# Third step of the second pass quantized into the buffer of the selected weights, other order of its first steps, the weight scale spread two pairs later, other counts of unread products

## The chip, the cores and the metric

The kernel runs on one core of a Trainium2 chip. The metric is the device time of one execution in microseconds (us). The kernel before took 354.45 us (median of three runs, 354.33 to 355.01 us). One further execution was recorded by the profiler; its own time stands in the table below.

## The reference

x is (128, 64, 1024), float32. Every batch has one of 16 conditions, and each condition a 64x64 matrix. The result of the conditional product goes through a quantized linear layer of 1024 to 1024 and is added to x:

```python
y = jnp.einsum('bct,bcd->bdt', x, weights[condition])
input_scale  = jnp.maximum(jnp.max(jnp.abs(y)) / 448.0, 1e-12)
x_q = jnp.round(jnp.clip(y / input_scale, -448.0, 448.0))
weight_scale = jnp.maximum(jnp.max(jnp.abs(weight)) / 448.0, 1e-12)
weight_q = jnp.round(jnp.clip(weight / weight_scale, -448.0, 448.0))
out_q = jnp.einsum('bsi,oi->bso', x_q, weight_q)
result = x + out_q * (input_scale * weight_scale) + bias
```

Both scales are one number each, so no y can be quantized before every y has been computed.

## The kernel before, in words

Two batches make a pair: 128 rows of x (512 KB) with 1024 elements each. There are 64 pairs and two passes over them. Buffers in on-chip memory are a row of 49 slots of 512 KB and one more; eight slots take incoming x in turn (pair p in slot p modulo 8), the others hold y.

**Pass 1** (`y_of`, L347 to L361). For each pair PE multiplies eight blocks of 128x128 of x with the pair's block-diagonal matrix in `w_sel`, which GpSimd (POOL) fills with two copies of 64x64 (`select`, L293 to L308; four places, so a place is filled anew once the pair four before it is done). ScalarE (ACT) copies y from the accumulation memory into a slot (L437), VectorE (DVE) takes the largest absolute value of each row (`reduce_y`, L483). SyncE (SP) issues the load of pair p+8 when pair p is done (L224), the eight parts of the linear layer's weights between pairs 0 and 21 (L242), and stores of the 14 y that find no slot, called spilled (L229). DVE takes the maxima of the weight parts beside its own work (L492), and at pair 30 the maximum over them, `part_max` (L495). At pair `W_SCALE_AT` PE spreads it over the partitions (`spread_max`, L339), DVE makes the scale from it (`scales`, L469 to L474, called behind the maximum of pair `W_SCALE_AT - 1`), and POOL, which waits for the scale ahead of its selection for pair 36, rounds the weights two parts at a time (`round_w`, L312); DVE clips them (L501). The last three pairs, 61 to 63, are not copied: their y stays in accumulation memory (`IN_PSUM`).

**Between the passes** PE runs five unread products (`keep_busy`, L345), spreads the maximum over all y, runs eight more, and starts the second pass. The first step is rounded and clipped in three pieces (L448, L545). At the very beginning PE runs eight unread products as well (L367), until the first x is there.

**Pass 2** works on the pairs in the order of the list `order`; the n-th of them is called step n. Each step has five parts: ACT rounds y to integers into one of two buffers of `x_q` (`round_y`, L439 to L441, once the product two steps before is done), DVE clips them (`clip`, L523), PE makes 16 products of 128x512 (`product`, L381), DVE adds the bias to x (`add_bias`, L530) and then the scaled product (`finish`, L537), and SP stores the slot (`store`, L256). DVE's order is fixed: finish n, clip n+2, bias for n+1. The product of step n waits for finish n-2, whose half of the accumulation memory it takes, and for clip n.

x must be loaded again, into a slot that is free (`load_again`, L251; the slot is given by `x_slot2`): mostly the slot of the y that has just been rounded. Only the x of pairs 61 and 62 is still there at the beginning; that of pair 63 lay in the extra slot, which the bias takes. Spilled y come back into slots of stored results (`y_back`, L262). SP works its list strictly in order, so a wait in it holds up all that stands behind it.

Of the kernel before, what the change touches and what calls it, by code (L numbers as in the profile page):

```python
# [6 lines left out]
I16 = mybir.dt.int16  # L7
# [17 lines left out]
def adaln_ffn_kernel(nc: bass.Bass, x, cond, cond_w, ffn_wt, ffn_b, out):  # L25
# [30 lines left out]
    W_SCALE_AT = 32  # L56
# [42 lines left out]
    N_PSUM = len(IN_PSUM)  # L99
    N_X = N_PSUM - 1  # L100
    order = list(IN_PSUM) + list(range(PLACED, PAIRS - N_PSUM)) + kept + spilled
# [6 lines left out]
    def y_before(n):  # L108

        return n + 1 if n == N_X else n if n == N_X + 2 else n - 1  # L110

    def x_slot2(n):

        if n < N_X:
            return x_slot(order[n])
        if n >= LAST:
            return x_slot2(n - 16)
        if n in (N_X + 1, N_X + 3):
            return x_slot2((n - N_X) // 2)
        return y_slot2(y_before(n))  # L120
# [15 lines left out]
    with ExitStack() as ctx:  # L136
# [24 lines left out]
        cond_raw = consts[0:1, 2 * P:2 * P + B].bitcast(I32)  # L161

# [53 lines left out]
        def _(sp):  # L216
# [27 lines left out]
            def load_again(n):  # L244
                if n in (N_X + 1, N_X + 3):
                    sp.wait_ge(s_stored[(n - N_X) // 2], 16)
                elif n >= LAST:
                    sp.wait_ge(s_stored[n % RING], 16 * (n // RING - 1))
                else:
                    sp.wait_ge(s_round, y_before(n) + 1)  # L250
                sp.dma_start(slots[:, x_slot2(n), :], x_rows[order[n] * P:(order[n] + 1) * P, :]  # L251
                             ).then_inc(s_xback[n % RING], 16)
# [14 lines left out]
            sp.dma_start(bias, ffn_b.rearrange("(a o) -> a o", a=1).broadcast_to([P, O])).then_inc(s_bias, 16)  # L267
            for n in range(PAIRS - 1):
                if n == 2:
                    load_again(n + 2)  # L270
                if 2 <= n < PAIRS - 3:
                    load_again(n + 3)
                store(n)
                if n < 2:
                    load_again(N_X + n)
                for j in range(N_SPILL):
                    if after_store(j) == n - LAG:
                        y_back(j)
# [52 lines left out]
        def _(pe):  # L331
# [34 lines left out]
            for _ in range(8):  # L366
                pe.matmul(unread[:, 0:P], ones, ones, start=True, stop=True)  # L367
# [9 lines left out]
            keep_busy(8).then_inc(s_warm, 1)  # L377

            def product_half(buf, n, c):
                half_out = slice(n * BANK, (n + 1) * BANK)  # L380
                return pe.matmul(ps_o[:, buf, half_out], x_q[:, buf, c * P:(c + 1) * P].bitcast(F16),  # L381
                                 w_qt[:, c, half_out], start=(c == 0), stop=(c == TC - 1))
# [5 lines left out]
            def product(turn, r):  # L388
                product_waits(turn, r)
                for c in range(TC):  # L390
                    for n in range(HALVES):
                        last = product_half(r % 2, n, c)
                last.then_inc(s_main, 1)

            pe.wait_ge(s_warm, 1)
            for c in range(TC):
# [5 lines left out]
                for n in range(HALVES):  # L402
                    last = product_half(0, n, c)
            last.then_inc(s_main, 1)
            for r in range(1, RING):
                product(0, r)
            with pe.Fori(1, TURNS - 1) as turn:
                for r in range(RING):
                    product(turn, r)
            for r in range(RING - 1):  # L410
                product(TURNS - 1, r)
            product_waits(TURNS - 1, RING - 1)
            for c in range(TC):
                last = product_half((RING - 1) % 2, 0, c)
# [8 lines left out]
        def _(act):  # L423
# [15 lines left out]
            def round_y(n, y):  # L439
                act.wait_ge(s_main, n + 1)  # L440
                act.activation(x_q[:, n % 2, :], y, ACT.Copy, scale=scal[:, 1:2]).then_inc(s_round, 1)  # L441

            act.wait_ge(s_scal, 2)
            for n in range(PAIRS):
# [5 lines left out]
                elif n < N_PSUM:  # L450
# [8 lines left out]
        def _(dve):  # L459
# [61 lines left out]
            def clip(n):  # L521
                dve.wait_ge(s_round, n + 1)
                dve.tensor_scalar(x_q[:, n % 2, :].bitcast(F16), x_q[:, n % 2, :], -Q_MAX, Q_MAX, ALU.max, ALU.min  # L523
# [54 lines left out]
```

## Time and profile before

| | before |
|---|---|
| median of 3 runs | 354.45 us (354.33 to 355.01) |
| profiled execution | 357.19 us |
| its span | 355.4 us |
| TensorE (PE) busy | 347.1 us, 98% |
| VectorE (DVE) busy | 269.3 us, 76% |
| ScalarE (ACT) busy | 137.4 us, 39% |
| GpSimd (POOL) busy | 40.5 us, 11% |
| mean granted clock of PE | 0.994 |
| DMA, mean over the span | 337 GB/s |
| pass 1, first product to last | 5.75 to 123.57 us |
| pass 2, first product to last | 126.88 to 352.46 us |

The span is the recorded part of the execution; the profiled execution's own time is a little longer, and the timed runs were made without the profiler. All times below count from the span's start. The column of PE counts busy time by modelled ends, so back-to-back products show as one busy stretch, and 98% says where PE had work, not that it ran at full clock. A float32 product shows as two records.

### The profile page before, as it was taken

The numbers are of one execution on the slowest core, as the hardware profiler recorded it, in microseconds if no ns is written. First come the engines' busy times: TensorE is split into PE (matmuls) and PEld (weight loads), VectorE is DVE, ScalarE is ACT, GpSimd is POOL, SyncE is SP. The second block draws the span as 40 slices with busy tenths as digits, with TensorE's granted clock in tenths as the row PEclk, the third lists the DMA queues.
The fourth block names the chain that finished last, engine by engine and source line by source line (L and its number), as shares of the span: only waits on it lengthen the run. The fifth ranks groups of instructions, "written<-read, shape, count | busy, mean of one in ns | idle before, by whom it ended". The sixth has DMA issues, their size and how long they took to land.

```text
span 355.4 us, 5569 instructions
## 1 busy us (share of the span) xinstructions
PE 347.1 (98%) x2089; PEld 222.9 (63%) x2089; DVE 269.3 (76%) x288; ACT 137.4 (39%) x128; POOL 40.5 (11%) x144
## 2 busy tenths in 40 slices
PE   7999999999999998899999999999999999999996
PEld 7999999999999943344444444444444444444443
DVE  0566999768786863878778787877878787787876
ACT  1555555555555233132323333232333323233330
POOL 3222222255632000000000000000000000000000
PEclk9999999999999999899999999999999999999999
DMA  7999999999996227799999999999999999999884
GB/s 267 416 408 409 413 415 419 416 416 419 416 419 260 61 87 255 254 310 383 350 369 355 377 362 357 366 357 365 368 361 374 298 309 295 308 309 382 308 289 177
DMA packets 33428, 119.79 MB, mean 337 GB/s; under 512 B 3713, under 2 KB 3970, under 8 KB 33410
## 3 DMA queue, kind: packets, MB, share of 16 engines
q1 hardware_dynamic: 33408, 119.55, 91.1%
q8 instruction: 11, 0.18, 0.2%
q14 instruction: 7, 0.06, 0.0%
q10 hardware_dynamic: 2, 0.00, 0.0%
HBM read 78.64 MB, written 40.89 MB: 336 GB/s over the span
## 4 chain that ended last, share of the span: by engine, by line
PE 86%; DVE 10%; DMA 3%; ACT 1%; issue 0%; SPq 0%; DVEq 0%
PE ps_o L381 60%; PE ps_y L359 24%; DVE y_max L483 6%; DMA slots<-in_x 3%; DVE w_max L492 3%; PE ps_o L359 1%; DVE slots L537 0%; DVE slots L530 0%; ACT x_q L441 0%; PE ps_o L345 0%; ACT slots L437 0%; PE ps_o L339 0%; PE ps_y L418 0%; PE ps_o L418 0%; ACT x_q L448 0%
## 5 line engine op out<-in xcount | busy, mean ns | idle before, releaser
L381 PE MATMUL ps_o<-w_qt,x_q 128*128 128x512 f16 x1016 | 221.2, 381 | 2.7 <-DVE x_q L523 2.7
L381 PEld LDWEIGHTS ps_o<-w_qt,x_q 128*128 128x128 f16 x1016 | 99.6, 98 | 124.2 <-DVE slots L537 3.1
L441 ACT ACTIVATE x_q<-slots,scal 128x1024 int16<-128x1024 f32 x61 | 70.1, 1148 | 145.1 <-PE ps_o L381 145.1
L359 PE MATMUL ps_y<-w_sel,slots 128*128 128x128 f32 x1008 | 115.2, 278 | 0.9 <-DMA slots<-in_x 0.9
L359 PEld LDWEIGHTS ps_y<-w_sel,slots 128*128 128x128 f32 x1008 | 114.9, 195 | 1.1 <-issue 1.1
L537 DVE SCALAR_TENSOR_TENSOR slots<-ps_o,scal,slots 128x1024 f32<-128x1024 f32 (+1 forms) x65 | 82.1, 1263 | 41.9 <-PE ps_o L381 41.5
L483 DVE TENSOR_REDUCE y_max<-slots 128x1 f32<-128x1024 f32 x61 | 74.2, 1220 | 31.6 <-ACT slots L437 31.3
L437 ACT ACTIVATE slots<-ps_y 128x1024 f32<-128x1024 f32 x61 | 62.5, 1024 | 54.1 <-PE ps_y L359 53.3
L530 DVE TENSOR_TENSOR slots<-slots 128x1024 f32<-128x1024 f32 x64 | 77.9, 1219 | 5.3 <-DMA slots<-in_x 5.3
L305 POOL COPY w_sel<-slots 64x64 f32 x128 | 30.2, 236 | 75.0 <-PE ps_y L359 69.1
L523 DVE TENSOR_SCALAR x_q<-x_q 128x1024 f16<-128x1024 int16 x63 | 26.4, 419 | 0.7 <-ACT x_q L441 0.7
L492 DVE TENSOR_REDUCE w_max<-slots 128x1 f32<-128x1024 f32 x8 | 9.7, 1210 | 0.0
L312 POOL TENSOR_SCALAR w_qt<-slots,scal 128x1024 int16<-128x1024 f32 x8 | 9.1, 1139 | 0.8
L367 PE MATMUL ps_o<-x_q 128*128 128x128 f32 x16 | 3.8, 430 | 1.1 <-DVE x_q L476 1.1
L367 PEld LDWEIGHTS ps_o<-x_q 128*128 128x128 f32 x16 | 3.5, 330 | 1.1 <-DVE x_q L476 1.1
L448 ACT ACTIVATE x_q<-ps_o,scal 128x128 int16<-128x128 f32 (+2 forms) x3 | 1.4, 542 | 6.6 <-DVE scal L474 6.6
L501 DVE TENSOR_SCALAR w_qt<-w_qt 128x1024 f16<-128x1024 int16 x8 | 3.5, 437 | 0.0
L345 PE MATMUL ps_o<-w_qt 128*128 128x512 f16 x13 | 3.1, 379 | 0.0
L441 ACT ACTIVATE x_q<-ps_y,scal 128x1024 int16<-128x1024 f32 x2 | 2.2, 1118 | 2.3 <-PE ps_o L381 2.3
L345 PEld LDWEIGHTS ps_o<-w_qt 128*128 128x128 f16 x13 | 1.3, 98 | 1.1
L359 PE MATMUL ps_o<-w_sel,slots 128*128 128x128 f32 x16 | 1.9, 275 | 0.0
L359 PEld LDWEIGHTS ps_o<-w_sel,slots 128*128 128x128 f32 x16 | 1.9, 192 | 0.0
(28 smaller groups left out, 15.0 us busy)
## 6 DMA issues: line engine op xcount, KB each, us to landing
slots<-in_x SPq DMA_DIRECT2D x124, 512.0 KB, 6.6
out<-slots SPq DMA_DIRECT2D x63, 512.0 KB, 6.4
y_dram<-slots SPq DMA_DIRECT2D x14, 512.0 KB, 9.9
slots<-y_dram SPq DMA_DIRECT2D x14, 512.0 KB, 7.4
slots<-in_ffn_wt SPq DMA_DIRECT2D x8, 512.0 KB, 8.9
slots<-in_x SPq DMA_DIRECT2D x4, 256.0 KB, 3.9
slots<-in_cond_w SPq DMA_DIRECT2D x1, 512.0 KB, 3.8
slots<-in_ffn_b SPq DMA_DIRECT2D x1, 512.0 KB, 3.7
```

Of the source, the lines that this page charges most:

```text
L305: last = pool.tensor_copy(w_sel[h * C:(h + 1) * C, q, h * D:(h + 1) * D], w_all[h * C:(h + 1) * C, bass.ds(idx[2 * (q % 2) + h], 1), :] .r ...
L312: pool.tensor_scalar(w_int(c), w_raw(c), scal[:, 0:1], 0.0, ALU.mult, ALU.add).then_inc(s_wint, 1)
L359: last = pe.matmul(y_at(p)[:, c * P:(c + 1) * P], slots[:, x_slot(p), c * P:(c + 1) * P], w_sel[:, p % SELS, :], start=True, stop=True)
L367: pe.matmul(unread[:, 0:P], ones, ones, start=True, stop=True)
L381: return pe.matmul(ps_o[:, buf, half_out], x_q[:, buf, c * P:(c + 1) * P].bitcast(F16), w_qt[:, c, half_out], start=(c == 0), stop=(c == T ...
L437: act.activation(slots[:, slot, :], ps_y[:, p % 2, :], ACT.Copy).then_inc(s_ycopy, 1)
L441: act.activation(x_q[:, n % 2, :], y, ACT.Copy, scale=scal[:, 1:2]).then_inc(s_round, 1)
L483: dve.tensor_reduce(y_max[:, p:p + 1], y, axis=AX_X, op=ALU.max, apply_absolute_value=True).then_inc(s_yred, 1)
L492: link(dve.tensor_reduce(w_max[:, c:c + 1], w_raw(c), axis=AX_X, op=ALU.max, apply_absolute_value=True))
L523: dve.tensor_scalar(x_q[:, n % 2, :].bitcast(F16), x_q[:, n % 2, :], -Q_MAX, Q_MAX, ALU.max, ALU.min).then_inc(s_xq, 1)
L530: dve.tensor_tensor(xn, xn, bias, ALU.add).then_inc(s_biased, 1)
L537: dve.scalar_tensor_tensor(xn, product, scal[:, 2:3], xn, ALU.mult, ALU.add).then_inc(s_fin, 1)
```

## The change

Four things. In the second pass pair 55 becomes step 2 and pair 63 step 3 (before, 63 was step 2 and 55 step 3). Step 2 (`AHEAD`) is rounded and clipped in the place of `w_sel`, which has the size of one buffer of `x_q`, and its rounding waits for no product. The loads of x for the first steps follow from this: step 2 is loaded into its own y's slot after its rounding, steps 3 and 4 into the slots of results 0 and 1 once these are stored, and from step 5 on as before. Third, `W_SCALE_AT` goes from 32 to 34. Fourth, ten unread products stand at the beginning in place of eight, and six behind the second spreading in place of eight.

```diff
-    W_SCALE_AT = 32
+    W_SCALE_AT = 34
...
-    N_PSUM = len(IN_PSUM)
-    N_X = N_PSUM - 1
-    order = list(IN_PSUM) + list(range(PLACED, PAIRS - N_PSUM)) + kept + spilled
+    N_X = 2
+    AHEAD = 2
+    order = [PAIRS - 3, PAIRS - 2, PLACED, PAIRS - 1] + list(range(PLACED + 1, PAIRS - len(IN_PSUM))) + kept + spilled
...
     def y_before(n):
-        return n + 1 if n == N_X else n if n == N_X + 2 else n - 1
+        return n if n == AHEAD else n - 1
+
+    def result_before(n):
+        return n - 3 if AHEAD < n <= AHEAD + 2 else n - 16 if n >= LAST else None
 
     def x_slot2(n):
         if n < N_X:
             return x_slot(order[n])
-        if n >= LAST:
-            return x_slot2(n - 16)
-        if n in (N_X + 1, N_X + 3):
-            return x_slot2((n - N_X) // 2)
-        return y_slot2(y_before(n))
+        return y_slot2(y_before(n)) if result_before(n) is None else x_slot2(result_before(n))
...
+        x_q_ahead = w_sel[:, :, :].rearrange("p q d -> p (q d)").bitcast(I16)
+
+        def x_q_of(n):
+            return x_q_ahead if n == AHEAD else x_q[:, n % 2, :]
...
             def load_again(n):
-                if n in (N_X + 1, N_X + 3):
-                    sp.wait_ge(s_stored[(n - N_X) // 2], 16)
-                elif n >= LAST:
-                    sp.wait_ge(s_stored[n % RING], 16 * (n // RING - 1))
+                m = result_before(n)
+                if m is None:
+                    sp.wait_ge(s_round, y_before(n) + 1)
                 else:
-                    sp.wait_ge(s_round, y_before(n) + 1)
+                    sp.wait_ge(s_stored[m % RING], 16 * (m // RING + 1))
...
+            load_again(AHEAD)
             for n in range(PAIRS - 1):
-                if n == 2:
-                    load_again(n + 2)
-                if 2 <= n < PAIRS - 3:
+                if AHEAD <= n < PAIRS - 3:
                     load_again(n + 3)
                 store(n)
-                if n < 2:
-                    load_again(N_X + n)
+                if n < AHEAD:
+                    load_again(n + 3)
...
-            for _ in range(8):
+            for _ in range(10):
                 pe.matmul(unread[:, 0:P], ones, ones, start=True, stop=True)
...
-            keep_busy(8).then_inc(s_warm, 1)
+            keep_busy(6).then_inc(s_warm, 1)
...
             def round_y(n, y):
-                act.wait_ge(s_main, n + 1)
-                act.activation(x_q[:, n % 2, :], y, ACT.Copy, scale=scal[:, 1:2]).then_inc(s_round, 1)
+                if n != AHEAD:
+                    act.wait_ge(s_main, n + 1)
+                act.activation(x_q_of(n), y, ACT.Copy, scale=scal[:, 1:2]).then_inc(s_round, 1)
...
             def clip(n):
                 dve.wait_ge(s_round, n + 1)
-                dve.tensor_scalar(x_q[:, n % 2, :].bitcast(F16), x_q[:, n % 2, :], -Q_MAX, Q_MAX, ALU.max, ALU.min
+                dve.tensor_scalar(x_q_of(n).bitcast(F16), x_q_of(n), -Q_MAX, Q_MAX, ALU.max, ALU.min
                                   ).then_inc(s_xq, 1)
```

The products of step 2 read their stationary operand through the same `x_q_of`.

SP's list at the beginning of the second pass, before; `out_ready` is a finished step, `y_rounded` a rounded one, `out_stored0` the landing of the store of step 0:

```order
L267 DMA slots<-in_ffn_b 128x1024 [waits y_done]
L256 DMA out<-slots 128x1024 [waits out_ready]
L251 DMA slots<-in_x 128x1024 [waits y_rounded]
L256 DMA out<-slots 128x1024 [waits out_ready]
L251 DMA slots<-in_x 128x1024 [waits out_stored0]
L251 DMA slots<-in_x 128x1024 [waits y_rounded]
L251 DMA slots<-in_x 128x1024 [waits out_stored1]
L256 DMA out<-slots 128x1024 [waits out_ready]
L251 DMA slots<-in_x 128x1024 [waits y_rounded]
```

And the same place after the change:

```order
L272 DMA slots<-in_ffn_b 128x1024 [waits y_done]
L256 DMA slots<-in_x 128x1024 [waits y_rounded]
L261 DMA out<-slots 128x1024 [waits out_ready]
L256 DMA slots<-in_x 128x1024 [waits out_stored0]
L261 DMA out<-slots 128x1024 [waits out_ready]
L256 DMA slots<-in_x 128x1024 [waits out_stored1]
L256 DMA slots<-in_x 128x1024 [waits y_rounded]
L261 DMA out<-slots 128x1024 [waits out_ready]
L256 DMA slots<-in_x 128x1024 [waits y_rounded]
```

The load of step 2 moved ahead of the first store; the loads of steps 3, 4 and 5 follow, of which those of 3 and 4 now wait for stores 0 and 1, where before those of 3 and 5 did.

ACT's list around the start of the second pass, before (`product_done` counts finished products):

```order
L448 ACTIVATE x_q<-ps_o,scal 128x128 [waits scales_ready]
L448 ACTIVATE x_q<-ps_o,scal 128x256
L448 ACTIVATE x_q<-ps_o,scal 128x640
L441 ACTIVATE x_q<-ps_y,scal 128x1024 [waits product_done] x2
L441 ACTIVATE x_q<-slots,scal 128x1024 [waits product_done] x47
```

And after:

```order
L453 ACTIVATE x_q<-ps_o,scal 128x128 [waits scales_ready]
L453 ACTIVATE x_q<-ps_o,scal 128x256
L453 ACTIVATE x_q<-ps_o,scal 128x640
L446 ACTIVATE x_q<-ps_y,scal 128x1024 [waits product_done]
L446 ACTIVATE w_sel<-slots,scal 128x1024
L446 ACTIVATE x_q<-ps_y,scal 128x1024 [waits product_done]
L446 ACTIVATE x_q<-slots,scal 128x1024 [waits product_done] x46
```

The rounding from a slot into `w_sel` stands between the two from accumulation memory, with no wait of its own.

PE's list around the spreading of the weights' maximum, before (pairs 31, then 32 and 33):

```order
L359 MATMUL ps_y<-w_sel,slots 128x128 [waits x_loaded7,y_copied,w_sel_ready]
L359 MATMUL ps_y<-w_sel,slots 128x128 x7
L339 MATMUL ps_o<-x_q,part_max 128x128 [waits max_of_each_partition]
L359 MATMUL ps_y<-w_sel,slots 128x128 [waits x_loaded0,y_copied,w_sel_ready]
L359 MATMUL ps_y<-w_sel,slots 128x128 x7
L359 MATMUL ps_y<-w_sel,slots 128x128 [waits x_loaded1,y_copied,w_sel_ready]
L359 MATMUL ps_y<-w_sel,slots 128x128 x7
```

And after, from the same pair on:

```order
L363 MATMUL ps_y<-w_sel,slots 128x128 [waits x_loaded7,y_copied,w_sel_ready]
L363 MATMUL ps_y<-w_sel,slots 128x128 x7
L363 MATMUL ps_y<-w_sel,slots 128x128 [waits x_loaded0,y_copied,w_sel_ready]
L363 MATMUL ps_y<-w_sel,slots 128x128 x7
L363 MATMUL ps_y<-w_sel,slots 128x128 [waits x_loaded1,y_copied,w_sel_ready]
L363 MATMUL ps_y<-w_sel,slots 128x128 x7
L343 MATMUL ps_o<-x_q,part_max 128x128 [waits max_of_each_partition]
```

The spreading moved from behind pair 31 to behind pair 33.

## Rows read from the trace of the kernel before

**Rows 1.** Chain that ended last, in order of time: start us, us, what
```profile
1.23 4.39 DMA slots<-in_x
...
65.78 0.08 DVE part_max L495
...
66.39 51.81 PE ps_y L359 x464
...
134.00 1.16 ACT x_q L441
135.17 5.23 DMA slots<-in_x
140.43 1.24 DVE slots L530
...
143.52 207.18 PE ps_o L381 x952
```
**Rows 2.** Timeline, 127 to 149 us: start us, us, engine, line, [idle before <-releaser]
```profile
127.14 1.12 ACT L441 ACTIVATE x_q<-ps_y,scal 128x1024 int16<-128x1024 f32 x1
...
131.86 0.34 SPq L256 DMA_DIRECT2D out<-slots  x1
...
135.54 0.43 SPq L256 DMA_DIRECT2D out<-slots  x1
...
137.45 1.15 ACT L441 ACTIVATE x_q<-slots,scal 128x1024 int16<-128x1024 f32 x1 [2.31 <-PE ps_o L381]
...
140.91 1.15 ACT L441 ACTIVATE x_q<-slots,scal 128x1024 int16<-128x1024 f32 x1 [2.31 <-PE ps_o L381]
...
148.72 1.15 ACT L441 ACTIVATE x_q<-slots,scal 128x1024 int16<-128x1024 f32 x1 [6.67 <-PE ps_o L381]
```
**Rows 3.** One stretch: us, busy of PE, PEld, DVE, ACT, POOL, PEclk, DMA, GB/s
```profile
144.00:146.00 2.00, 2.00 (x6) 0.66 (x5) 1.90 (x2) 0.00 (x0) 0.00 (x0) 0.50 0.71 215
```
**Rows 4.** Timeline of PE, beginning of the span
```profile
1.13 3.76 PE L367 MATMUL ps_o<-x_q 128*128 128x128 f32 x16 [1.13 <-DVE x_q L476]
5.75 59.51 PE L359 MATMUL ps_y<-w_sel,slots 128*128 128x128 f32 x512 [0.86 <-DMA slots<-in_x]
```
**Rows 5.** Stretches of pass 1, same columns as rows 3
```profile
5.75:10.10 4.35, 4.35 (x20) 4.35 (x21) 0.00 (x0) 0.57 (x1) 1.43 (x7) 1.00 0.98 396
12.00:20.00 8.00, 8.00 (x74) 8.00 (x74) 4.98 (x5) 4.82 (x5) 2.15 (x10) 1.00 1.02 411
30.00:64.00 34.00, 34.00 (x307) 34.00 (x307) 31.45 (x28) 19.53 (x20) 8.88 (x39) 1.00 1.03 415
```
**Rows 6.** Issues between 130 and 150 us: stores (L256), then loads (L251)
```profile
DMA to landing us min/median/max: 2.6/5.2/7.1
...
DMA to landing us min/median/max: 4.3/5.8/7.9
```
**Rows 7.** Between the passes: unread products (timeline); clips of the first pieces (line)
```profile
124.93 1.89 PE L345 MATMUL ps_o<-w_qt 128*128 128x512 f16 x8
...
L545 DVE TENSOR_SCALAR x_q<-x_q x3: 195/228/328, 126.3 to 127.3; 128x128 f16<-128x128 int16 x1, 128x256 f16<-128x256 int16 x1, 128x640 f16<-128x640 int16 x1
```
**Rows 8.** Timeline around pair 32
```profile
65.29 1.02 ACT L437 ACTIVATE slots<-ps_y 128x1024 f32<-128x1024 f32 x1 [0.76 <-PE ps_y L359]
...
66.35 1.22 DVE L483 TENSOR_REDUCE y_max<-slots 128x1 f32<-128x1024 f32 x1 [0.50 <-ACT slots L437]
...
67.99 0.16 DVE L474 RECIPROCAL scal<-scale 128x1 f32<-128x1 f32 x1
...
68.22 1.02 ACT L437 ACTIVATE slots<-ps_y 128x1024 f32<-128x1024 f32 x1 [1.90 <-PE ps_y L359]
...
68.70 0.51 POOL L305 COPY w_sel<-slots 64x64 f32 x2 [2.76 <-PE ps_y L359]
```
**Rows 9.** Load of pair 33: issue, and time to landing
```profile
L224 SPq DMA_DIRECT2D slots<-in_x x1: 328/328/328, 54.6 to 54.6; - x1
...
DMA to landing us min/median/max: 11.7/11.7/11.7
```

More of the change, by code:

```diff
@@ L376, in _, with product_half @@
             spread_max(1)
-            keep_busy(8).then_inc(s_warm, 1)
-            def product_half(buf, n, c):
+            keep_busy(6).then_inc(s_warm, 1)
+            def product_half(buf, n, c, weights):
                 half_out = slice(n * BANK, (n + 1) * BANK)
-                return pe.matmul(ps_o[:, buf, half_out], x_q[:, buf, c * P:(c + 1) * P].bitcast(F16),
+                return pe.matmul(ps_o[:, buf, half_out], weights[:, c * P:(c + 1) * P].bitcast(F16),
                                  w_qt[:, c, half_out], start=(c == 0), stop=(c == TC - 1))
@@ L386, in product_waits, with product @@
                 pe.wait_ge(s_xq, turn * RING + (r + 1))
-            def product(turn, r):
+            def product(turn, r, weights):
                 product_waits(turn, r)
@@ L391, in product @@
                     for n in range(HALVES):
-                        last = product_half(r % 2, n, c)
+                        last = product_half(r % 2, n, c, weights)
                 last.then_inc(s_main, 1)
@@ L402, in _ @@
                 for n in range(HALVES):
-                    last = product_half(0, n, c)
+                    last = product_half(0, n, c, x_q_of(0))
             last.then_inc(s_main, 1)
             for r in range(1, RING):
-                product(0, r)
+                product(0, r, x_q_of(r))
             with pe.Fori(1, TURNS - 1) as turn:
                 for r in range(RING):
-                    product(turn, r)
+                    product(turn, r, x_q[:, r % 2, :])
             for r in range(RING - 1):
-                product(TURNS - 1, r)
+                product(TURNS - 1, r, x_q[:, r % 2, :])
             product_waits(TURNS - 1, RING - 1)
             for c in range(TC):
-                last = product_half((RING - 1) % 2, 0, c)
+                last = product_half((RING - 1) % 2, 0, c, x_q[:, 1, :])
             last.then_inc(s_main, 1)
@@ L449, in _ @@
                                        ).then_inc(s_round if end == TC else s_rfirst, 1)
-                elif n < N_PSUM:
+                elif order[n] in IN_PSUM:
                     round_y(n, y_at(order[n]))
```

## The prediction

> **What bounds the kernel now.** I read the chain of waits in order of time first. Nearly all of it is TensorE (PE), so what can be won is what PE loses between its instructions. The chain leaves PE three times [rows 1]: at 65.78 us for VectorE's (DVE's) maximum of the weights, at 123.6 to 126.9 us for the scale between the passes, and at 134.00 us, where ScalarE (ACT) rounds, a transfer of 5.23 us follows, and DVE adds the bias, finishes step 2 and clips, until PE goes on at 143.52 us. The last place is the dearest. A step of the second pass ends when ACT starts to round (it waits for that product): step 3 ends at 140.91 us, step 4 at 148.72 us [rows 2]. Undisturbed, a step takes 3.45 us (134.00 to 137.45). So place three costs 7.81 - 3.45 = **4.36 us**. About 2.8 us of it is standing still, the other 1.55 us is half clock: 1.00 to 0.50 granted (2.4 to 1.2 GHz) after the pause [rows 3]; half clock that costs 1.55 us has lasted 3.1 us.
>
> PE starts at 1.13 us with eight unread products (3.76 us), stands until 5.75 us and then runs pass 1 slowly: 20 records in 4.35 us, later 74 in 8.00 us [rows 4, 5]. The column PEclk shows 1.00 there, but 0.218 us a record against 0.108 us is half rate; I trust the durations. At full rate these 20 would have taken 2.16 us, so the late rise costs 2.2 us.
>
> The third reading is the DMA. In the stretches from 12 to 20 and from 30 to 64 us its share is 1.02 and 1.03 at 411 and 415 GB/s [rows 5]: the queue does not run empty there. A load then lands when what stands ahead of it has been moved, however early it is issued.
>
> **Place three: the order of steps, and w_sel as third buffer (terms C, D).** Before, pair 63 is step 2. Its x was overwritten by the bias and must be loaded into the slot of pair 55, whose y is first rounded in step 3, after product 1. Hence rounding at 134.00 us, load at 135.17 us, landing at 140.41 us. Now pair 55 is step 2 and rounded into w_sel, which nobody reads after the last y. ACT rounds step 1 from 127.14 us for 1.12 us [rows 2] and can go on at once with step 2, until 128.26 + 1.15 = 129.41 us. Its x is issued at 129.43 us and, with the 5.23 us of the old load, lands at 134.7 us; DVE wants it at about 135.6 us. That wait goes.
>
> Next in line is x of step 3 (pair 63): it waits for the landing of store 0, issued at 131.86 us; the shortest store took 2.6 us [rows 2, 6], so it is issued at 134.5 us (135.2 us if the load beside it slows it). With 5.23 us it lands at 139.7 to 140.4 us. DVE wants it at 139.1 us, and by the reckoning below it may be as late as 141.1 us. No loss.
>
> Then x of step 4 (pair 56), formerly behind the rounding of step 4, now waits for the landing of store 1, and SyncE (SP) is held up meanwhile: behind it stand load 5 and store 2. Store 1 is issued at about 135.5 us as before. Stores of this stretch took 2.6 to 7.1 us with median 5.2 us, loads 4.3 to 7.9 us [rows 6]. Deadline: at 3.45 us a step, step 5 ends at 134.00 + 13.8 = 147.8 us and PE starts its next product 0.2 us ahead of such an end. Between a landed x and the product that DVE then frees lay 3.1 us (140.41 to 143.52 us, bias, finish, clip [rows 1]), so load 4 has to land by 144.5 us. The 7.1 us of store 1 fell where three loads shared the queue with it; now only load 3 is ahead of it and nothing is issued behind it before it lands. I take 4.7 us, between the shortest and the median: landed at 140.2 us. Load 4 then has the first place in an empty queue, and I take 4.6 us, near the shortest: 144.8 us. That is 0.3 us late. Ends: 0 (store 4.0, load 4.3) and, with 7.1 and 4.7 us, 147.3 us: 2.8 us late.
>
> The Trainium skill ("DMA: Bandwidth & Descriptors", section "Anatomy of one DMA") puts a transfer at 2.0 us plus its bytes at 436 GB/s, an estimate of 3.2 us for 512 KB, on GpSimd's path, with the write receipt as most of the fixed part, heaviest when HBM is the target; that speaks against hanging a load on a landed store. By its figure the load would land at 135.5 + 3.2 + 3.2 = 141.9 us and place three would cost nothing. The rows [rows 6] say 2.6 to 7.1 us for stores, so for most of them the page is too fast.
>
> Gain of place three: 4.36 - 0.3 = **4.1 us**, up to 4.36; with load 4 late by 2.8 us at best 1.6 us.
>
> **Unread products between the passes (term B).** Eight start at 124.93 us and end 1.89 us later, at 126.82 us, and the first product at 126.88 us waits for them. The first clipped piece is there at 126.31 + 0.195 = 126.51 us [rows 7]. With six of them (0.216 us each, a sixteenth of a step) PE is ready at 126.39 us, and the clip ends the wait at 126.55 us. Gain **0.3 us**; ends 0 and 0.43 us.
>
> **Pass 1: weight scale at pair 34, ten unread products (terms A1, A2).** Pair 31 ends at 65.26 us; PE waits for part_max, and pair 32 ends at 68.19 us (ACT 65.29 and 68.22) [rows 8]. A pair takes 51.81 / 29 = 1.787 us [rows 1], so 2.93 - 1.787 = 1.14 us are lost, of which the spreading product itself is 0.22 us. Two pairs later the maximum is long there: 0.92 us gained. But a new wait comes. GpSimd (POOL) waits for the weight scale before it selects for pair 36, and had them ready at 69.2 us, 4 us ahead of need (three pairs on from 68.19 us, less 0.2). Now the scale comes after DVE has reduced pair 33. Let A be the start of ACT's copy of pair 33. DVE starts 1.06 us after the copy's start (65.29 to 66.35), the reciprocal is done 1.80 us later (68.15), POOL's copy begins 0.55 us later (68.70) and takes 0.51 us [rows 8]: A + 3.92 us. PE wants pair 36 at A + 0.22 + 3.57 - 0.20 = A + 3.59 us. So PE waits about 0.35 us, and 0.57 us are left.
>
> Ten unread products end 0.85 us later, at about 5.74 us, just as x lands: no loss (end: 0.1 us), and PE has no pause ahead of pair 0. Does the clock rise earlier? The trace bounds it: with the pause it rose 4.35 us after work resumed; after the pause of place three 3.1 us after. From 1.13 us this gives 4.3 to 5.5 us, so up to 2.2 us; with nothing changed, 0. I take 1.7 us, nearer the upper end. But little of it arrives, since the queue is full. Load 33 is issued at 54.6 us and lands 11.7 us later, at 66.3 us [rows 9]; with 0.14 us to PE (the first x landed at 5.62, PE works from 5.75 us [rows 1, 4]) pair 33 starts at 66.4 us. Without waits PE wants it at 66.9 us (65.26 + 1.787 us, less the 0.2 us by which a pair's first product lies ahead of the end of the pair before). So PE can be at most **0.45 us** early there, however fast it began; the rest becomes short waits for x. Pass 1 gains 0.57 + 0.45 = **1.0 us**; ends 0.5 us and, if queue and POOL bind neither, 0.92 + 1.7 = 2.6 us.
>
> **Sum.** 1.0 + 0.3 + 4.1 = 5.4 us. Against the profiled execution of 357.19 us (span 355.4 us) this is 351.8 us; the timed runs lie 2.74 us lower (354.45 us), which gives **349.0 us**. From the fifth step on PE runs through (207.18 us for 952 products [rows 1]), so the pace and the tail stay. A change under 0.2% (0.7 us) can't be told from none.
>
> **Rivals.**
> *Load 4 comes late (chance 0.12).* Store 1 takes its 7.1 us again and the load 4.7 to 5.2 us: PE stands 2.8 to 3.3 us and pays the half clock of 1.55 us again. Nothing is left of the 4.36 us, and 1.3 us are gained in all: **353.1 us**. For it: the rows of before. Against it: fewer transfers beside it.
> *Slower (0.04).* The same hold-up of SP with both at the slow end of the rows, 7.1 and 7.9 us: landing at 150.5 us, 6.0 us late, with 1.55 us of half clock 7.55 us, against 1.3 + 4.36 = 5.66 us that all else gains: **356.3 us**. It decides once store and load together exceed 13.1 us. Between the two lies a case of no difference (0.04).
> *The queue is no cap (0.12).* If the loads land earlier because they are issued earlier, and POOL is in time, pass 1 gives 2.6 us: **347.4 us**. Against it: a share above 1 in both stretches.
> *The unread products change nothing (0.10).* The clock rises as late as before, pass 1 gives 0.57 us: **349.5 us**.
> The forecast has 0.58. Faster: 0.58 + 0.10 + 0.12 + 0.12 = 0.92; same 0.04; slower 0.04. The range goes from just below the third rival to a load 4 that is late by 1.6 us with the clock fallen once (1.3 + 1.55 = 2.85 us over the forecast): 347.3 to 351.9 us. Left out are the two late-load cases and the one between them.
>
> **What would show it.** In the trace after: no wait of DVE for x of 4.8 us any more, PE's granted clock at 1.00 through the first steps of pass 2, ACT rounding step 2 into w_sel right behind step 1, load 4 issued at the landing of store 1, and DVE's bias for step 4 waiting for it by some tenths. In pass 1: pair 0 partly at full rate, then several waits of PE for x between pairs 28 and 33 with about 1.2 us in all, a wait of 0.3 to 0.4 us for w_sel at pair 36, and landing times of the loads unmoved. I am wrong if PE stands again before step 6 for more than 1 us, or if pass 1 gains over 2 us.

## The result, and the profile after

The changed kernel takes 351.64 us (median of 7 runs, 351.39 to 352.02 us), the kernel before on the same chip 354.33 us (7 runs, 352.66 to 355.43 us); the ratio is 0.9929, with a 95% interval of 0.99 to 0.9957. The time went down by 2.7 us, where 5.4 us were forecast, and lies in the range by 0.3 us only, on the slow side of the forecast 349.0 us.

The profiled executions say something else: 357.19 us before, 351.91 us after, 5.3 us less, spans 355.4 and 350.2 us. After's profiled execution lies at its median, before's lay 2.9 us above its own. This difference is what the experiments had to explain.

| | before, profiled | after, profiled |
|---|---|---|
| execution / span | 357.19 / 355.4 us | 351.91 / 350.2 us |
| mean granted clock | 0.994 | 1.000 |
| first product of pair 36 | about 73.4 us | 72.60 us |
| first product of pass 2 | 126.88 us | 125.98 us |
| from there to the end of the span | 228.5 us | 224.2 us |

The timeline of PE in the kernel after (start us, us, what, [idle before <-releaser]):

```profile
1.13 4.51 PE L371 MATMUL ps_o<-x_q 128*128 128x128 f32 x20 [1.13 <-DVE x_q L481]
5.68 2.02 PE L363 MATMUL ps_y<-w_sel,slots 128*128 128x128 f32 x16
8.07 54.24 PE L363 MATMUL ps_y<-w_sel,slots 128*128 128x128 f32 x480 [0.37 <-DMA slots<-in_x]
62.74 5.77 PE L363 MATMUL ps_y<-w_sel,slots 128*128 128x128 f32 x48 [0.43 <-DMA slots<-in_x]
68.35 0.39 PE L343 MATMUL ps_o<-x_q,part_max 128*128 128x128 f32 x2
68.57 3.74 PE L363 MATMUL ps_y<-w_sel,slots 128*128 128x128 f32 x32
72.60 44.93 PE L363 MATMUL ps_y<-w_sel,slots 128*128 128x128 f32 x400 [0.29 <-POOL w_sel L309]
...
125.98 7.07 PE L385 MATMUL ps_o<-w_qt,x_q 128*128 128x512 f16 x32 [0.27 <-DVE x_q L550]
132.89 3.62 PE L385 MATMUL ps_o<-w_qt,w_sel 128*128 128x512 f16 x16
136.34 209.09 PE L385 MATMUL ps_o<-w_qt,x_q 128*128 128x512 f16 x968
```

The ten products reach up to pair 0, and pair 0 takes 2.02 us, full rate (before, the first 20 records took 4.35 us [rows 5]). PE then waits for x twice: 0.37 us at pair 1 and 0.43 us at pair 31. It waits for w_sel at pair 36; the line says 0.29 us, but the two pairs from 68.57 us would have ended at 72.14 us at their pace of 1.787 us, so 0.46 us are lost. In pass 2 it does not stop again; the 9.5 us from 134.00 to 143.52 us of [rows 1] have no counterpart. The chain of waits of the kernel after shows the load queue in pass 1:

```profile
49.43 13.18 DMA slots<-in_x
...
62.74 5.78 PE ps_y L363 x48
...
125.98 219.45 PE ps_o L385 x1016
```

x of pair 31 was issued at 49.43 us and took 13.18 us. Before, PE was 1.6 us later at this place and the load landed at 62.5 us all the same: issued earlier, it waited longer. The stretches after (columns as in rows 3) show the same full queue as [rows 5] and no half clock where [rows 3] had 0.50:

```profile
12.00:20.00 8.00, 8.00 (x74) 8.00 (x74) 5.29 (x5) 4.95 (x5) 2.33 (x10) 1.00 1.03 415
30.00:64.00 34.00, 33.57 (x297) 33.15 (x297) 31.67 (x28) 19.24 (x19) 8.82 (x38) 1.00 1.03 415
140.00:146.00 6.00, 6.00 (x29) 2.74 (x28) 4.64 (x6) 2.29 (x2) 0.00 (x0) 1.00 0.91 287
```

And the first steps of pass 2 in the timeline after, which answer to [rows 2]:

```profile
127.47 1.16 ACT L446 ACTIVATE w_sel<-slots,scal 128x1024 int16<-128x1024 f32 x1
...
128.65 0.33 SPq L256 DMA_DIRECT2D slots<-in_x  x1
...
134.40 0.34 SPq L261 DMA_DIRECT2D out<-slots  x1
...
139.37 0.81 SPq L256 DMA_DIRECT2D slots<-in_x  x2
139.99 1.15 ACT L446 ACTIVATE x_q<-slots,scal 128x1024 int16<-128x1024 f32 x1 [2.31 <-PE ps_o L385]
...
142.87 1.23 DVE L535 TENSOR_TENSOR slots<-slots 128x1024 f32<-128x1024 f32 x1 [1.26 <-DMA slots<-in_x]
143.45 1.15 ACT L446 ACTIVATE x_q<-slots,scal 128x1024 int16<-128x1024 f32 x1 [2.31 <-PE ps_o L385]
```

ACT rounds into w_sel behind step 1, x of step 2 is issued at 128.65 us, store 1 at 134.40 us, and SP hangs on its landing until 139.37 us, when x of step 4 goes out. It lands 3.5 us later. DVE waits 1.26 us for it, and PE is not held up: steps end at 139.99 and 143.45 us, 3.46 us apart.

### The profile page after: what moved, and what is told of

Read it like the earlier page. It is cut to its first block, busy times and chain, and to the rows that moved or that the text cites. A ratio compares the mean times of both kernels' runs of the same rounds, so it can differ in the third digit from the quotient of the medians.

```text
span 350.2 us, 5573 instructions
## 1 busy us (share of the span) xinstructions
PE 344.6 (98%) x2091; PEld 221.6 (63%) x2091; DVE 269.3 (77%) x288; ACT 137.2 (39%) x128; POOL 40.6 (12%) x144
## 4 chain that ended last, share of the span: by engine, by line
PE 91%; DMA 5%; DVE 1%; ACT 0%; SPq 0%; issue 0%; POOLq 0%; POOL 0%; ACTq 0%; DVEq 0%
PE ps_o L385 63%; PE ps_y L363 27%; DMA slots<-in_x 5%; PE ps_o L363 1%; DVE y_max L488 0%; PE ps_o L349 0%; ACT slots L441 0%; PE ps_y L422 0%; PE ps_o L422 0%; SPq L227 0%; DVE all_max L476 0%; DVE slots L542 0%; PE ps_o L343 0%; POOL w_sel L309 0%; SPq L237 0%
## 5 line engine op out<-in xcount | busy, mean ns | idle before, releaser
L385 PE MATMUL ps_o<-w_qt,x_q 128*128 128x512 f16 x1000 | 216.2, 379 | 0.3 <-DVE x_q L550 0.3
L385 PEld LDWEIGHTS ps_o<-w_qt,x_q 128*128 128x128 f16 x1000 | 97.8, 98 | 118.5 <-PE ps_o L349 0.7
L446 ACT ACTIVATE x_q<-slots,scal 128x1024 int16<-128x1024 f32 x60 | 68.9, 1149 | 138.4 <-PE ps_o L385 138.4
L363 PEld LDWEIGHTS ps_y<-w_sel,slots 128*128 128x128 f32 x1008 | 113.2, 192 | 2.2 <-issue 1.3
L441 ACT ACTIVATE slots<-ps_y 128x1024 f32<-128x1024 f32 x61 | 62.5, 1024 | 53.4 <-PE ps_y L363 51.1
L371 PEld LDWEIGHTS ps_o<-x_q 128*128 128x128 f32 x20 | 4.3, 331 | 1.1 <-DVE x_q L481 1.1
L385 PE MATMUL ps_o<-w_qt,w_sel 128*128 128x512 f16 x16 | 3.6, 379 | 0.0
L385 PEld LDWEIGHTS ps_o<-w_qt,w_sel 128*128 128x128 f16 x16 | 1.6, 98 | 1.9
```

Source lines behind the costliest of these rows:

```text
L363: last = pe.matmul(y_at(p)[:, c * P:(c + 1) * P], slots[:, x_slot(p), c * P:(c + 1) * P], w_sel[:, p % SELS, :], start=True, stop=True)
L385: return pe.matmul(ps_o[:, buf, half_out], weights[:, c * P:(c + 1) * P].bitcast(F16), w_qt[:, c, half_out], start=(c == 0), stop=(c == TC ...
L441: act.activation(slots[:, slot, :], ps_y[:, p % 2, :], ACT.Copy).then_inc(s_ycopy, 1)
L446: act.activation(x_q_of(n), y, ACT.Copy, scale=scal[:, 1:2]).then_inc(s_round, 1)
```

## Experiments

Each was timed in five rounds beside the kernel before on its chip. Sets: E1 to E4, E5 to E8, E9 to E12, E13 to E16. Medians of before in the four sets: 353.98, 353.77, 354.58, 354.46 us.

### E1: the kernel before once more

No edit.

> The kernel before, unchanged, timed again with span and granted clock of every execution. Theory C (clock): the profiled execution of before (357.19 us, clock 0.994) had a half-clock stretch of 3.1 us after the pause of the second pass and a late rise at the start, and the timed executions mostly had not. Then most executions show a mean granted clock of 0.998 or more and 352.5 to 355.5 us, and those at 0.994 to 0.996 lie 1.5 to 3 us higher. Theory P (pause): all executions show 0.994 to 0.996, and the timed ones are shorter because the transfers in the pause are shorter; then time and clock do not go together.

Measured: 354.16 us (12 runs). Eleven executions have a clock of 1.000 and 353.03 to 354.84 us, one has 0.995 and 357.14 us. With the runs of before in all four sets these are 98 timed executions: 89 at 0.999 or more with 352.87 to 355.52 us, and 9 at 0.994 or 0.995 with 355.54 to 357.14 us. The profiled execution that the prediction was worked from (357.19 us, 0.994) is of the second kind, which is one in eleven. E1's profiled execution is of the first kind (354.22 us, 1.000). Its timeline of PE:

```profile
5.95 2.02 PE L359 MATMUL ps_y<-w_sel,slots 128*128 128x128 f32 x16 [1.07 <-DMA slots<-in_x]
8.57 54.21 PE L359 MATMUL ps_y<-w_sel,slots 128*128 128x128 f32 x480 [0.59 <-DMA slots<-in_x]
63.22 2.02 PE L359 MATMUL ps_y<-w_sel,slots 128*128 128x128 f32 x16 [0.44 <-DMA slots<-in_x]
65.21 0.49 PE L339 MATMUL ps_o<-x_q,part_max 128*128 128x128 f32 x2
...
126.19 13.99 PE L381 MATMUL ps_o<-w_qt,x_q 128*128 128x512 f16 x64
142.11 205.63 PE L381 MATMUL ps_o<-w_qt,x_q 128*128 128x512 f16 x952 [1.94 <-DVE x_q L523]
```

and its chain of waits in the pause:

```profile
134.48 4.51 DMA slots<-in_x
...
142.11 205.63 PE ps_o L381 x952
```

Three things differ from the rows of the prediction. Pair 0 runs at full rate though PE stood for 1.07 us ahead of it; so x of pair 31 holds PE (0.44 us), and there is no wait for part_max at pair 32. The second pass starts at 126.19 us, 0.2 us later than after. And the pause is 1.94 us, as the load took 4.51 us and not 5.23 us, with the clock at 1.00 throughout: four steps of 3.45 us from 126.19 us end at 140.0 us, so the place costs 2.1 us, not 4.36 us. The half clock is seen in the last line as well: the same 952 records took 207.18 us before [rows 1] and 205.63 us here, 1.55 us less. Start of the second pass (0.69 us), pause (0.72 us) and half clock (1.55 us) make 2.96 us, which is all of the 2.97 us between the two profiled executions.

Theory C holds for the half clock: time and clock go together. Theory P's shorter transfer is true as well, as a smaller part (0.7 us), but not its constant clock. For the late rise at the start theory C does not hold as stated. It leaves no sign in the mean clock, and it is not rare: of the eight traces of kernels with eight products at the beginning, five have pair 0 at half rate (before, E2, E3, E7, E9) and three at full rate (E1, E5, E15).

### E2, E3, E4: one part of the change at a time

E2 is the kernel after with the three other numbers as before:

```diff
-    W_SCALE_AT = 34
+    W_SCALE_AT = 32
...
-            for _ in range(10):
+            for _ in range(8):
...
-            keep_busy(6).then_inc(s_warm, 1)
+            keep_busy(8).then_inc(s_warm, 1)
```

> The order of the first steps and the third buffer in w_sel alone; weight scale at pair 32, eight and eight unread products as before. By the profiled execution place three is worth 4.1 us. Theory C: against the timed runs of before only the standing still is saved, 2.0 to 2.8 us (351.5 to 352.3 us), and its own executions differ by less than 1 us. Theory P: 4.1 us (350.2 us) less what the transfers were shorter.

Measured: 352.48 us (351.22 to 352.99), ratio 0.9953 (0.9929 to 0.9977): 1.5 us faster than before. PE runs through from its first product of pass 2. The 4.1 us of the profiled execution are not there, and theory C's 2.0 us is missed too. The executions spread over 1.8 us. The profiled one (352.61 us, clock 1.000) began like that of before: pair 0 at half rate, no wait for x up to pair 31, then 0.65 us for part_max:

```profile
5.55 59.50 PE L363 MATMUL ps_y<-w_sel,slots 128*128 128x128 f32 x512 [0.66 <-DMA slots<-in_x]
...
126.67 7.08 PE L385 MATMUL ps_o<-w_qt,x_q 128*128 128x512 f16 x32
```

Its second pass begins 0.48 us later than E1's (126.67 against 126.19 us). Less this, E1's 2.1 us for the place leave 1.6 us, and the two profiled executions are 1.61 us apart.

E3 is `W_SCALE_AT = 34` in the kernel before.

> The weight scale two pairs later alone. By the rows 0.92 us less a wait of 0.35 us for w_sel at pair 36: 0.5 to 0.6 us faster in the profile up to the end of pass 1, as long as loads of x are not late. Rival (queue): with PE already early in the timed runs, x of pairs 31 to 33 binds and the gain stays, since part_max is late by the same amount; rival (nothing): pass 1 of the timed runs gains under 0.3 us. In both the pause of the second pass stays.

Measured: 355.31 us, ratio 1.0031 (1.0007 to 1.0056): slower. Six of 12 executions had a clock of 0.994 or 0.995 (355.62 to 356.73 us); the other six 353.69 to 355.00 us. The profile shows the old wait at pair 32 gone and the new one there (73.05 us, 0.29 us for w_sel), so the mechanics are as worked out, but not what the time did.

E4 is `range(10)` in place of `range(8)` at the beginning of the kernel before.

> Ten unread products at the beginning alone. The clock rises before pair 0 and PE would be 1.7 us early by pair 1; the load queue caps that: x of pair 31 lands at 62.5 us, x of pair 33 is not bound since part_max still holds PE at pair 32. Expected with the queue as cap: 0.4 to 0.7 us at the end of pass 1, with waits for x between pairs 28 and 31. Without the cap: 1.7 us. Nothing: 0 to 0.2 us, if the clock in the timed runs of before rises early anyway.

Measured: 353.43 us (352.82 to 354.33), 0.55 us under before's 353.98 us; ratio 0.9984 (0.9968 to 1.0001), an interval that just takes in no change. No execution has a fallen clock, and they spread over 1.5 us.

### E5: the pause filled

E3 with six unread products between steps 3 and 4, into a bank that is free then:

```diff
+                if r == 4:
+                    for _ in range(6):
+                        pe.matmul(ps_y[:, 0, BANK:], w_qt[:, 0, 0:P], w_qt[:, 0, BANK:], start=True, stop=True)
                 product(0, r)
```

> The kernel before with the weight scale at pair 34, and six unread products of 128x512 (1.3 us) into free accumulation memory between the products of steps 3 and 4, so that PE stands at most 1.3 us there. Scale 34 alone had half its executions at a clock of 0.995 and 355.6 to 356.7 us, the others at 0.999 or more and 353.7 to 355.0 us. Theory C (the half clock follows from the length of the pause): no execution at 0.995 is left and the median falls by 1.0 to 1.5 us to about 354.0 us, although the transfers and the end of the pause are the same. Rival (the slow executions are slow for their transfers, the clock is a by-product worth little): the median stays at 355 us or above and the spread stays. If the unread products themselves delay the product of step 4: 0.2 us or less.

Measured: 354.29 us (353.50 to 355.07), and not one of 12 executions under 0.999. In the profile the next product comes 2.06 us after the end of step 3, of which 1.46 us are filled and 0.61 us idle. This fits theory C but does not settle it. The kernel before had the fallen clock in only 1 of 19 executions on this chip, and E3 was not run here. Nor is the kernel faster than before beside it (353.77 us). E15 decides between the standing still and the slow transfers.

### E6, E7: the kernel after with one number put back

E6: `W_SCALE_AT = 32`.

> The kernel after with the weight scale back at pair 32. Theory Q (queue): with ten products at the start PE is held by the x of pairs 31 to 33, so the move of the scale is worth at most 0.2 us here: 351.5 to 352.0 us. Prediction's reckoning: 0.57 us of the gain are the scale's, so 352.2 us.

Measured: 351.45 us (351.19 to 351.81). Putting the weight scale back costs nothing: PE waits 0.44 us for x of pair 31 (63.13 us) and then has part_max without a wait, as theory Q says.

E7: eight products at the beginning.

> The kernel after with eight unread products at the beginning. Theory S (start): the half-clock stretch at the start is of a different length in every execution, and ten products end it ahead of pair 0; with eight the executions spread over 1 us or more (351.3 to 353 us) and the median is 0.3 to 0.8 us higher than with ten (351.6 us, spread 0.6 us). Rival: no difference, median within 0.2 us and the same spread.

Measured: 352.29 us (351.32 to 352.45). E6 on the same chip, which has the scale at pair 32 besides, took 351.45 us; the kernel after took 351.64, 351.95 and 351.78 us in its three sets (first result, E12, E16). So eight cost 0.3 to 0.8 us, as theory S has it, with five of eight executions between 352.17 and 352.45 us. The profiled one is of these (352.45 us) and shows the late rise:

```profile
5.97 63.01 PE L363 MATMUL ps_y<-w_sel,slots 128*128 128x128 f32 x544 [1.08 <-DMA slots<-in_x]
```

At full rate these 34 pairs would show 61.0 us (2.02 us for the first and 1.787 us for each of the others). PE lost 2.0 us, and then never had to wait for x. With ten products pair 0 ran at full rate in seven of ten traces; in E10, E11 and E12 0.5 to 0.8 us were lost there.

### E8, E13: GpSimd's wait for the scale moved

The kernel after, with

```diff
-            pool.wait_ge(s_scal, 1)
             for k in range(TC // 2):
                 select(W_GROUP + k)
                 pool.wait_ge(s_sel, (W_GROUP + k + 1) * SELS)
+                if k == 0:
+                    pool.wait_ge(s_scal, 1)
```

> The kernel after, with GpSimd's wait for the weight scale moved behind its selection for pairs 36 to 39, right ahead of the rounding of the weights. The wait of PE for w_sel at pair 36 (0.3 to 0.5 us in the trace of after) goes: pass 1 ends 0.3 to 0.5 us earlier and the time is 351.2 to 351.4 us. Rival: the load queue takes the gain back at a later pair, and nothing changes (351.6 us).

Measured: 351.24 us (350.74 to 351.68), 0.2 us under E6. The wait at pair 36 is gone: PE runs 432 records from 68.56 us without a stop. Repeated beside the kernel after (E16) as E13:

> The kernel after with GpSimd's wait for the weight scale behind its first selection, again, beside the kernel after on the same chip. From the trace of its first run the wait at pair 36 is gone; 0.3 us faster than after, with a median 0.2 to 0.4 us lower. Rival: within 0.1 us of after.

> The kernel after, unchanged, beside the others of this set: 351.4 to 352.0 us, no execution below 0.999.

Measured: E13 351.14 us (350.87 to 351.56), E16 351.78 us (351.44 to 352.55). 0.64 us less, more than the 0.46 us that the wait cost; six executions each don't say how much more is real. Part of the difference between the two profiled executions (350.97 and 352.55 us) has nothing to do with the edit: x of pair 31 landed at 62.11 us in E13 (issued at 49.50 us) and at 62.92 us in E16 (issued at 49.63 us), ahead of the place that was changed. E16's also shows what the prediction reckoned with for load 4: store 1 took 5.9 us and load 4 3.6 us, it was late, and PE stood 0.18 us ahead of step 6 (147.34 us).

### E9: the scale at pair 34 alone, on another chip

> The weight scale at pair 34 alone, the same kernel as in the first set, on another chip. There half of its executions had a clock of 0.995 and 355.6 to 356.7 us, against about one in twenty of the kernel before. If the moved scale makes the fall likelier: again a third or more of the executions at 0.995. If it was that chip or chance: at most one in six, and a median within 0.5 us of before.

Measured: 354.28 us beside before's 354.58 us (ratio 1.0011, 0.999 to 1.0033), 2 of 12 executions at 0.995. One in six, so the halves of E3 were partly that set; with both sets it is 8 of 24 against 9 of 98 of the kernel before (in the sets of E3 and E9 themselves, 1 of 32 and 2 of 18). Why the fall should be more frequent there stays open. The pause in its profile was 1.68 us.

### E10: a lighter load queue

The kernel after with the spilled y stored and brought back in 128 of 1024 columns, so that these 14 pairs are not computed rightly:

```diff
-                sp.dma_start(y_dram[j * P:(j + 1) * P, :], slots[:, y_slot(p), :])
+                sp.dma_start(y_dram[j * P:(j + 1) * P, 0:P], slots[:, y_slot(p), 0:P])
```

> The kernel after, in which the spilled y are stored and brought back in their first 128 of 1024 columns only, so those 14 pairs are not computed rightly; it takes 14 x 448 KB out of the load queue of pass 1. Theory Q (the queue caps pass 1): PE no longer waits for x at pair 31, pairs 1 to 30 run without waits, and the second pass starts about 1.0 us earlier, at 125.0 us in the trace; the time is 350.6 us. Rival (the wait at pair 31 is something else): the wait stays and the time is 351.6 us.

Measured: 350.75 us (350.60 to 351.12), 1.2 us under E12 on the same chip. The timeline of PE:

```profile
5.66 61.81 PE L363 MATMUL ps_y<-w_sel,slots 128*128 128x128 f32 x544
...
71.57 44.93 PE L363 MATMUL ps_y<-w_sel,slots 128*128 128x128 f32 x400 [0.29 <-POOL w_sel L309]
...
124.95 7.07 PE L385 MATMUL ps_o<-w_qt,x_q 128*128 128x512 f16 x32 [0.27 <-DVE x_q L550]
```

No wait for x up to pair 33, and the second pass starts at 124.95 us, 1.03 us earlier than in the profile after and 0.60 us earlier than in E12's. From there on both take 224.15 us, so the lighter traffic of pass 2 gave nothing. The queue is the cap of pass 1; E14 shows it with a kernel that leaves nothing out.

### E11, E12: eight unread products between the passes

E11 is the kernel after with `keep_busy(8)`, E12 the kernel after.

> The kernel after with eight unread products behind the second spreading, as before. By the prediction six against eight are worth 0.3 us: 0.2 to 0.3 us slower than after. Rival: nothing, within 0.1 us.

> The kernel after, unchanged, on this chip, for comparison with the two before it: 351.4 to 351.9 us, clock 0.999 or more in every execution, spread under 1 us.

Measured: 352.21 us (351.72 to 353.44) and 351.95 us (351.48 to 352.07), 0.26 us apart, with spreads that overlap. From the spreading product to the first product of pass 2 the traces show 2.27 us (123.61 to 125.88) and 2.05 us (123.50 to 125.55).

### E14: the first spills stored later

E13 with

```diff
-                if p - 1 in spilled:
-                    spill(p - 1)
+                for q in spilled:
+                    if {13: 18, 15: 22, 18: 24, 21: 25, 23: 26}.get(q, q + 1) == p:
+                        spill(q)
```

> As the one before, and the stores of the first five spilled y are issued later (at pairs 18, 22, 24, 25, 26 in place of 14, 16, 19, 22, 24), so that x of pair 31 has two transfers of 512 KB less ahead of it and x of pair 33 one less; nothing is left out. If the queue caps pass 1 at pair 31 (theory Q): the wait for x there goes, the second pass starts about 1.0 us earlier than after's 125.6 to 126.0 us less 0.3 us for the GpSimd wait, and the time is 350.4 to 350.8 us. If the cap only moves to a later pair: 351.2 us.

Measured: 351.00 us (350.87 to 351.25), 0.14 us under E13 and 0.78 us under E16. The timeline of PE:

```profile
8.10 59.20 PE L365 MATMUL ps_y<-w_sel,slots 128*128 128x128 f32 x528 [0.76 <-POOL w_sel L310]
...
71.47 45.13 PE L365 MATMUL ps_y<-w_sel,slots 128*128 128x128 f32 x400 [0.38 <-DMA slots<-in_x]
...
125.06 7.07 PE L387 MATMUL ps_o<-w_qt,x_q 128*128 128x512 f16 x32 [0.27 <-DVE x_q L552]
```

Pairs 1 to 33 run through, and then x of pair 36 is late by 0.38 us: the cap moved, it did not go, as the second alternative said. Ratio to before 0.9903 (0.9876 to 0.993), E13's 0.9908 (0.988 to 0.9935): these two beat both kernels, and no other version that computes everything was faster.

### E15: a longer pause

The kernel before with one more reduction of DVE in the pause:

```diff
             for n in range(PAIRS - 2):
+                if n == 2:
+                    dve.tensor_reduce(y_max[:, 0:1], bias, axis=AX_X, op=ALU.max, apply_absolute_value=True)
                 finish(n)
```

> The kernel before with one more DVE reduction (1.22 us, of the bias, into a column that nobody reads any more) between the bias of step 2 and its finish, so the pause of PE grows from 1.7 to 2.7 us to 2.9 to 3.9 us. Theory C: the clock falls in most or all executions (0.994 to 0.996) and the kernel is slower by more than the 1.2 us: 2.2 to 2.9 us, 356.3 to 357.0 us. Rival (falls have nothing to do with the length of the pause): one in sixteen falls as before, and the kernel is 1.2 us slower, 355.3 us.

Measured: 356.56 us (354.48 to 359.03) beside 354.46 us. Ten of 12 executions at 0.990 to 0.995, two at 1.000 (354.48 and 354.92 us). So one more reduction of 1.2 us cost 2.1 us, and 10 of 12 executions have a fallen clock where the kernel before beside it has 4 of 17. The two at 0.990 (359.02 and 359.03 us) are slower than worked out; no trace shows why. The profiled one (clock 0.994):

```profile
138.35 1.23 DVE L530 TENSOR_TENSOR slots<-slots 128x1024 f32<-128x1024 f32 x1 [3.92 <-DMA slots<-in_x]
139.49 1.21 DVE L552 TENSOR_REDUCE y_max<-slots 128x1 f32<-128x1024 f32 x1
140.62 1.27 DVE L537 SCALAR_TENSOR_TENSOR slots<-ps_o,scal,slots 128x1024 f32<-128x1024 f32 x1
...
142.38 7.83 PE L381 MATMUL ps_o<-w_qt,x_q 128*128 128x512 f16 x29 [2.69 <-DVE x_q L523]
```

Its load took 4.34 us, less than the 4.51 us of E1, where the clock stayed. So the clock fell for the standing still, and not for slow transfers. The pause of 2.69 us is shorter than the 2.9 us and more that were expected, since this load came early.

Over all traces with such a pause: PE idle for 1.46 and 0.69, 1.68 and 1.94 us kept the clock (E4, E9, E1); 2.55, 2.66 and 2.69 us lost it (E3, before, E15).

## Why the prediction was right and wrong

**The step that failed is the first line of the sum: the terms were read from one execution and carried to the median by a constant of 2.74 us.** That constant stood for something. Of the 2.97 us by which the profiled execution lay above E1's, 1.55 us are the half clock after the pause, 0.72 us a longer pause, and 0.69 us a later start of the second pass, with the late rise at the beginning of the span ahead of it. All three lie in the places that the change mends. So the sum counted them as gained, and the constant took them off the time once more. For the half clock the 98 timed executions show it: 9 have the mean clock that goes with it. The pause differs from trace to trace (1.68 to 2.66 us where it is in one piece). The late rise is no rarity (five of eight traces), so its term keeps part of its worth. The sign of the trouble stood in the table of before: 2.74 us above the median, with a mean clock of 0.994. After, the same difference is 0.27 us.

**Terms C and D (place three), 4.1 us: mis-sized.** The mechanism was right. Every step of it is in the trace after: rounding into w_sel, the early load, SP held by store 1, load 4 as the new last. In the profiled executions the place gave 4.3 us; in E1's undisturbed one it held only 2.1 us. Of the 4.36 us, the 1.55 us of half clock are absent from ten executions in eleven, and 0.7 us (slower load) from E1's. E2, the part alone, gave 1.5 us by the medians.

**Load 4, 0.3 us late: close, on the safe side.** Store 1 took 5.0 us (4.7 forecast) and load 4 3.5 us (4.6 forecast), 8.5 us in all against 9.3 us. PE lost nothing in the profile after; in E16's, with 5.9 and 3.6 us, it stood 0.18 us. The sign said that DVE would wait for this load by some tenths; it waited 1.26 us, which PE's lead absorbed. The Trainium skill's figure ("DMA: Bandwidth & Descriptors", section "Anatomy of one DMA") of 3.2 us was too short for the store and near the load's 3.5 us, which stood at the head of the queue.

**Term B, 0.3 us: right in the traces.** 0.22 us there; the 0.26 us between the medians of E11 and E12 agree but are no more than their spread.

**Terms A1 and A2 (pass 1), 1.0 us: right in the profile, mis-sized for the median.** From the profile of before to that of after, pass 1 gained about 0.7 us (0.9 us at the start of pass 2, less term B). The cap was there, two pairs earlier than forecast: the sum put it at pair 33, and the one wait came at pair 31 (63 us) with 0.43 us, not several waits with about 1.2 us. E10 and E14 show that it is the queue. The wait for w_sel at pair 36 came, and cost 0.46 us for 0.35 us. But in E1's trace the clock rose early with eight products too, PE was at the cap already, and part_max held it no more; from there to the trace after, pass 1 gained nothing beyond term B. Where the clock rose late, as in the traces of before, E2 and E7, the ten products do win time up to the cap. E6 shows the moved scale to be worth nothing, E3 and E9 that alone it is worth nothing or less. Ten products gave 0.55 us in E4 and 0.3 to 0.8 us in E7. That they do so by taking away the executions with a late clock fits the traces (five of eight late with eight products; three of ten, and by less, with ten), but the timed executions show no sign of it that could be counted. With E2's 1.5 us, the 0.26 us for term B and 0.55 us for the ten products the medians give 2.3 us of the 2.7 us measured; the 0.4 us that are left are less than these medians can tell.

**A reading that was wrong, without effect on the sum.** The chain before does not leave PE three times only. From 34.90 to 65.78 us it runs through DVE, which reduces y and the weight parts without a gap; the rows of the prediction left these lines out:

```profile
34.92 1.03 ACT slots L437
35.98 1.22 DVE y_max L483
37.20 1.14 DVE w_max L492
...
63.37 2.41 DVE y_max L483 x2
```

So part_max came when it did because DVE had been full for 30 us. After, the chain in this stretch is PE and the load of pair 31.

**The rivals.** "The queue is no cap" fell. "The unread products change nothing" fell in the trace, where pair 0 ran at full rate; by the medians it is less sure, as E4's interval just takes in no change. The late load 4 with a fallen clock did not come in any of the executions of after. The rival that was missing: that the execution profiled is not the one that is timed.

What stays open: why E3 and E9 lost the clock in 8 of 24 executions. Each trace shows one execution, and the pause's length in the others is unknown. The gain of E13 over E16 beyond 0.46 us is not explained either.

## What to carry to other kernels

Compare the profiled execution's time and mean clock with the median before using its durations: a difference of 0.8% that holds a fallen clock or a long transfer is a list of terms that the median doesn't contain, and it can't be carried over as a constant. In a pass whose load queue is never empty, an earlier issue doesn't make an earlier landing: work out the tightest load first, since it caps every gain ahead of it. Standing still for 2.7 us cost more than 2.7 us here (1.55 us more). Unread products in such a pause may keep the clock up, but they have to be timed: E5 had no fallen clock in 12 executions and was still no faster than the kernel before on its chip.

## What the runs showed of the hardware

In the traces the clock fell after pauses of 2.55 us and more and not after 1.94 us and less; in the fallen state half clock lasted 3.1 us (1.55 us lost). At the start of the span the column PEclk showed 1.00 while products ran at half rate (0.218 us a record against 0.108 us), so the durations have to be read there. The moment of the rise differs between executions of one kernel: pair 0 took 2.02 us in E1 and over 3.5 us in the profile of before, with the same eight products ahead of it. The recorded mean clock was 1.000 in E2 and E7 too, where the first pairs lost about 2 us. Where the queue was full, 512 KB went through about every 1.3 us (x of pairs 9, 10 and 11 landed that far apart), and the load of pair 31 landed at 62.5 us when issued at 51.0 us (before) and at 62.6 us when issued at 49.4 us (after). From execution to execution its landing varied by 0.8 us with the issue at the same place (62.11 us in E13, 62.92 us in E16).
